# Column attention: another place for the transposes of the softmax weights, and for their copy

## The edit

On TensorE the transposes of the weights of step s-1 move up: they now stand directly behind the scores of s, ahead of the transposes of the output of s-3 and of `x2` of s-4. On ScalarE the copy of these transposes moves up in the same way: it is the first of the three copies of a step, not the last. No instruction is added or removed.

```diff
@@ TensorE, by_columns
                 if s.valid:
                     need(pe, staged, s.index * 2 + 2)
                     scores(LAST + s.index, c_q[:, s.par], c_k[:, s.par])
+                q = s.plus(-1)
+                if q.valid:
+                    weights_T(LAST + q.index, c_ex)
                 q = s.plus(-3)
                 if q.valid:
                     need(pe, lepe_added, q.index + 1)
...
                     four_transposes(ps_p[2], x2_st[:, q.par]).then_inc(hT_ready, 1)
-                q = s.plus(-1)
-                if q.valid:
-                    weights_T(LAST + q.index, c_ex)
                 q = s.plus(-3)
                 if q.valid:
                     need(pe, oT_done, q.index + 1)
@@ ScalarE, by_columns
             def by_columns(s):
+                q = s.plus(-1)
+                if q.valid:
+                    take_weights_T(LAST + q.index, c_exT)
                 q = s.plus(-3)
                 if q.valid:
                     need(act, oT_ready, q.index + 1)
...
                                          ).then_inc(hT_done, 1)
-                q = s.plus(-1)
-                if q.valid:
-                    take_weights_T(LAST + q.index, c_exT)
                 if s.valid:
                     exps(LAST + s.index, c_sc, c_ex, c_max)
```

## The computation

```python
attn_w = softmax(einsum('bhqnd,bhknd->bhnqk', qr, kr) + mask_w[None, None], axis=-1)
v1     = einsum('bhnqk,bhknd->bhqnd', attn_w, vr)             # along rows
attn_h = softmax(einsum('bqwnd,bkwnd->bwnqk', qr, kr) + mask_h[None, None], axis=-1)
out    = einsum('bwnqk,bkwnd->bqwnd', attn_h, v1)             # along columns
out    = out.reshape(B, H, W, C) + lepe
x      = x + out @ Wo.T + bo
logits = layernorm(x) @ gate_w + gate_b                       # then the experts
```

## Where the time went without the edit

| what | value |
|---|---|
| time, median of 3 | 4749.78 us (4748.46 to 4751.4) |
| the profiled execution | 4760.86 us, its span 4759.1 us |
| TensorE busy, whole span | 4093.4 us (86%) |
| VectorE, ScalarE, GpSimd busy | 67%, 55%, 46% |
| column stage | from about 1,700 us to about 2,820 us of the span |
| granted TensorE clock, mean of the span | 0.941 |
| GpSimd waiting for `lepe_in` by DMA, 1700 to 2820 us | 148.4 us in 10 waits |
| starts of the copy `c_exT` in one image of the column stage | 6.7 to 12.7 us apart, and two gaps of 22.3 and 16.9 us |

### Profiler output for the unedited kernel

One profiled execution on the slowest core, in us unless ns is written; L12 is line 12 of the kernel. 1 busy time (PEld: TensorE's weight loads), 2 busy tenths in 40 slices (PEclk: granted clock), 3 DMA queues, 4 the chain that ended last, 5 costly groups with the idle time before them and its releaser, 6 DMA issues.

```text
span 4759.1 us, 140278 instructions
## 1 busy us (share of the span) xinstructions
PE 4093.4 (86%) x55380; PEld 3738.4 (79%) x55380; DVE 3188.1 (67%) x6028; ACT 2601.0 (55%) x6569; POOL 2171.5 (46%) x2266
## 2 busy tenths in 40 slices
PE   6989888989798868787778881899999999999996
PEld 6888877878787757677767781888888898988995
DVE  5777776777543346676667672677777777777775
ACT  4767666767632257666656670444444454544443
POOL 2222222222100035576657677356556565665665
PEclk9999999999899879998889895999999999999998
DMA  6777777777689986545655552032122313132000
GB/s 178 219 203 214 202 200 200 216 202 214 176 185 314 255 213 206 173 129 183 189 176 144 172 136 101 25 109 96 61 83 76 109 45 113 43 112 104 9 0 1
DMA packets 834068, 688.28 MB, mean 145 GB/s; under 512 B 385464, under 2 KB 790352, under 8 KB 825024
## 3 DMA queue, kind: packets, MB, share of 16 engines
q1 hardware_dynamic: 738656, 510.49, 37.7%
q0 software_dynamic: 60000, 127.81, 8.0%
q10 hardware_dynamic: 34816, 41.95, 3.6%
HBM read 637.40 MB, written 292.67 MB: 195 GB/s over the span
## 4 chain that ended last, share of the span: by engine, by line
PE 67%; issue 10%; DMA 9%; DVE 6%; POOL 5%; SPq 2%; ACT 1%; DVEq 0%; POOLq 0%; ACTq 0%
PE ps_t L826 12%; PE ps_s L809 12%; PE ps_p L685 8%; PE ps_s L618 5%; PE ps_t L630 5%; PE ps_t L642 5%; PE ps_p L692 4%; PE ps_p L751 4%; PE ps_p L719 3%; DMA tok_g<-slot_table,slots_of 3%; DMA gate_logits<-lg_st 2%; PE ps_p L650 2%; PE ps_s L719 2%; PE ps_t L719 2%; PE ps_p L764 1%
## 5 line engine op out<-in xcount | busy, mean ns | idle before, releaser
L826 PE MATMUL ps_t<-w2x,h_high 128*128 128x256 f32 x4544 | 846.6, 288 | 30.8 <-DVE h_low L1313 30.8
L826 PEld LDWEIGHTS ps_t<-w2x,h_high 128*128 128x128 f32 x4544 | 719.6, 194 | 43.3 <-DVE h_low L1313 36.9
L826 PE MATMUL ps_t<-w2x,h_low 128*128 128x256 f32 x2272 | 647.3, 285 | 0.0
L968 ACT ACTIVATE h_raw<-ps_s,w1x 128x512 f32<-128x512 f32 x568 | 392.1, 690 | 450.4 <-PE ps_s L809 434.3
L809 PE MATMUL ps_s<-fT_high,w1x 128*128 128x512 f32 x2272 | 618.6, 394 | 6.8 <-DMA w1x<-w_halves,weights_of 2.9
L1313 DVE TENSOR_TENSOR h_low<-h_raw,h_high 128x512 fp32r<-128x512 f32 x568 | 383.2, 687 | 337.6 <-ACT h_high L971 337.6
L849 ACT ACTIVATE r_ex<-r_sc,r_max 128x64 f32<-128x64 f32 x2048 | 504.3, 335 | 79.7 <-DVE r_max L1042 79.7
L849 ACT ACTIVATE c_ex<-c_sc,c_max 128x64 f32<-128x64 f32 x2048 | 501.7, 335 | 33.5 <-DVE c_max L1042 32.2
L809 PEld LDWEIGHTS ps_s<-fT_high,w1x 128*128 128x128 f32 x2272 | 422.5, 188 | 101.4 <-issue 8.4
L1506 POOL DMA_INDIRECT xg<-out,tok_g x300 | 316.4, 1055 | 404.6 <-DVE yo L1301 218.2
L1430 POOL TENSOR_TENSOR xb_st<-x_in,bo_sb 128x512 f32<-128x512 f32 x128 | 167.2, 1307 | 683.7 <-DMA x_in<-in_x 683.7
(11 more groups left out here) (188 smaller groups left out, 9467.6 us busy)
## 6 DMA issues: line engine op xcount, KB each, us to landing
band<-in_bands ACTq DMA_DIRECT2D x128, 320.0 KB, 5.8
v_rows<-v_st SPq DMA_DIRECT2D x256, 132.0 KB, 3.5
v_in<-v_rows SPq DMA_DIRECT2D x128, 264.0 KB
x_in<-in_x SPq DMA_DIRECT2D x128, 256.0 KB, 3.8
xb_rows<-xb_st SPq DMA_DIRECT2D x256, 128.0 KB, 3.5
q_cols<-r_q SPq DMA_DIRECT2D x128, 256.0 KB, 3.0
k_cols<-r_k SPq DMA_DIRECT2D x128, 256.0 KB, 3.6
lepe_rows<-big SPq DMA_DIRECT2D x64, 512.0 KB, 10.1
```

Source lines behind the costliest of these rows:

```text
L826: last = nc.tensor.matmul(ps_t[:, C * i:C * i + C], x_[:, f, rows], w2_hl[par][w_][:, f, :], start=(k == 0), stop=(k == 3 * FB - 1))
L968: nc.scalar.activation(h_raw[:, f, :], ps_s[:, f % 2, :], ACT.Relu, bias=b1_sb[par][:, f:f + 1]).then_inc(relu_done, 1)
```

## Timing with the edit

New time over old: 1.0305, so slower.

The kernel with the change takes 4896.27 us (4887.98 to 4896.94, four runs) against 4749.12 us before: 3.05% longer, the ratio is 1.0305 with a 95% interval of 1.0287 to 1.0323. The profiled execution took 4887.98 us, its span is 4886.2 us, 127.1 us more than that of before.

The account below looks back on a forecast made before the run. It took a closed loop over three engines to bound column steps, 8.3 us against 6.74: 112 x 1.5 = 168 us, less some 10 from long DMA gaps, gives about +160 us, 4910 us, between 4850 and 4960.

Parts of the forecast that it names:

- no gap in an undisturbed column step: Column stage, TensorE: never idle in an undisturbed step, its groups following one another with a period of 6.74 us.
- First latency: TensorE, column step: weights' transposes directly behind the scores would wait some 0.5 us for VectorE's normalisation of the step before.
- Second latency: Column step: the projection needs ScalarE's outputs copy, now behind the weights' copy, so starts 2.8 to 2.9 us after weights' transposes.
- The loop: Column step: weights' transposes, projection, values' products, next scores, normalised result close in 8.3 us against 6.74, 1.5 us more.
- 112 steps alike: Column stage: of 128 steps, all but about 16 with long DMA gaps lose 1.5 us each, 168 us.
- beside VectorE's routing work: Column steps in which VectorE does extra routing work: claimed to have the same 8.3 us loop too.
- The long gaps: Column stage: about 16 steps hold long DMA gaps (22.3 and 16.9 us), giving back a microsecond or two each, some 10 summed.
- The way to no slowdown: Column stage paced by transfers, slower steps only eating into waits (148.4 us for convolution's rows); stays 4750 us; within 0.2%: 0.05.
- the short distances between the gaps: Column stage: sign held against transfers pacing the stage and absorbing the slower steps; no size given.

## Afterwards

### Why the prediction was right, and which of its terms were mis-sized

The main cause is a closed chain over three engines that the change put into the column steps. Its length, 8.17 us, replaced the 6.74 us that TensorE's own work takes in an undisturbed step, and most of the 128 steps carry such a loss into the total: 4896.27 us against 4749.12, 147 us more.

- The forecast held that TensorE had no gap in an undisturbed column step, so that moving work could only lose time. It did: in such steps its groups follow without a break before, and instructions and busy times are nearly the same after (140278 instructions, VectorE 3183 against 3188 us, ScalarE 2585 against 2601).
- First latency: in the forecast the weights' transposes directly behind the scores were to wait some 0.5 us for VectorE's normalisation, as both use one accumulator. The trace has 0.48 us, and the transposes start 1.61 us behind the scores (forecast 1.5 to 1.55).
- Second latency: in the forecast the projection was to start 2.8 to 2.9 us behind the weights' transposes, behind two copies on ScalarE. It starts 2.70 us behind them (2307.40 to 2310.10 us), 0.96 us after TensorE is free for it.
- That these two belong to one loop and are not two separate losses was borne out by four kernels. With ScalarE's order changed alone the kernel took 4953.95 us beside 4743.33 before, more than with the whole change, though the first wait was gone from its undisturbed steps: they took 8.52 us, as the length of the loop gives. With TensorE's order changed alone it took 4845.81, with steps of 7.7 to 7.8 us. With the whole change and 0.44 us of other transposes moved from the second wait into the first it took 4901.04: the second wait grew by those 0.44 us. With the whole change, but the outputs' transposes and their copy put ahead of the weights' on both engines, so that the projection's operand is off the chain, it took 4768.8, with a step of 6.77 us.
- The loop was put at 2.8 + 2.72 + 1.24 + 1.55 = 8.3 us (weights' transposes to projection, to the values' products, to the next scores, to the normalised result). It measured 2.70 + 2.71 + 1.15 + 1.61 = 8.17 us, so a step lost 1.43 us where the forecast had 1.5.
- The forecast gave that loss to 112 steps alike, 168 us. The starts of ScalarE's copy of the weights' transposes show 115 distances between steps that were under 15 us before, and they grew by 148 us in all, 1.29 us each. Only 38 of them had some 6.7 us before, and they lost 1.5 us each. The 58 that had 7 to 9 us before, more than TensorE's own work already, lost 1.1 us each. The 19 longer ones, most of them beside VectorE's routing work, lost 1.5 us each, as the forecast said of such steps. This term was sized too large by 20 us.
- The long gaps were counted as 16, at one or two microseconds given back by each, and yet put into the sum as some 10 us. The trace has 12 (one at the stage's start, then six and five), and they gave back 20 us in all. The one at the burst of the next image's queries and keys went from 23.0 to 20.1 us on average of six, and the second of an image from 17.1 to 16.6 on average of five. This term was sized too small, by 10 us.
- So the traces make it 148 less 20, or 128 us, where the forecast had 160. The two profiled executions are 127 us apart, and the medians 147, because the profiled execution of the kernel before lay 12 us above its median and the other 8 us below. No trace places these 20 us, and that 4910 came within 14 us of 4896 is luck to that extent. The range of 4850 to 4960 us held the time.
- The way to no slowdown, a stage paced by its transfers whose waits would take up the longer steps, is refuted: GpSimd waits 138.5 us for the convolution's rows in place of 148.4, the long gaps gave back only 20 us, and DMA's share of the stage fell from 0.59 to 0.52. The forecast held the short distances between the gaps against it, rightly.
- The clock had at most a small part in it: the granted clock of the column stage is 0.89 after and 0.90 before, and TensorE's weight loads took 10.5 us more in the whole execution (3748.9 against 3738.4).

How this loop is found in a profile: no engine is full in it. In the column stage TensorE's multiplications fill 81% of the time before (905.1 of 1120 us) and 75% after (945.5 of 1260 us), its weight loads 75% and 68%, VectorE 68% and 61%, and the others less. The Trainium skill, in "Perfetto Trace Analysis" under "Optimization Strategy", advises to look for the gaps of the engine in question, to find the semaphore behind them, and to make that dependency start sooner or complete faster. The trace agrees on where to look: both gaps name their releasers, VectorE's `o` and ScalarE's `oT_sb`. But starting the weights' transposes and their copy sooner is what opened both gaps; here the measurement decides what is worth starting sooner.

### What to carry to other kernels

When an engine runs several steps' parts in order, each part behind another hides the latency of what stands two places on; before moving one up, ask what it stood in front of, and follow its consumer's queue on the other engine too. Write down the closed chain over the engines (here values, normalisation, transposes, copy, copy, projection, values) and compare its length with the busiest engine's work: the longer one is the time of a step. Filling idle time does not shorten such a chain: here 0.44 us of work moved into one gap came back as 0.44 us more of the other. Taking a link off the chain did: with the outputs' copy ahead of the weights' the kernel took 4768.8 us in place of 4896.27.

### What the runs showed of the hardware

A longer wait may have cost more than its own length, by the clock. With ScalarE's order changed alone, TensorE waited 3.76 us for VectorE in one step of an image and was at a granted clock of 0.50 (1.2 GHz) afterwards. Another wait of 2.00 us followed, for ScalarE's copy, and the clock stayed at 0.50 for a further 8.9 us: the weight loads for the projection took 3.06 us in place of 1.59, and those for the logits behind them 2.04. With the whole change TensorE waited 4.74 us for VectorE in the same step and was at 0.50 afterwards too, but the second wait was 0.29 us. The projection's loads took 2.70 us, those for the logits 1.08, and the clock was at 1.00 again 6 us behind the end of the first wait, where it had taken 12 us. Waits for the same copy alone did not lower it: in the 8 us just ahead of that step, with a wait of 1.60 us on the row of the multiplications, the clock was 1.00. That the second wait prolonged the low clock was read from these two traces, not tested. The Trainium skill, in "TensorE: Matmul & The Clock Gate", Part 1, says that the clock gate has just two states, 1.2 and 2.4 GHz, that the slow one is its default and that activity releases it. The rows agree with the two rates: windows at 0.50 and at 1.00, and durations nearly twice as long (projection, 3.06 against 1.59 us).
